# Reordering four VectorE steps and one GpSimd step in a software-pipelined ViT block

### Which function is being tuned?

```python
h = L0_tok(x)                       # patchify (1024 tokens x 768), linear to 192, layernorm
h = layernorm(h + L0_attn(h))       # 12 heads of 16, linear attention with elu+1 features and a gate
h = layernorm(h + L0_ffn(h))        # what follows is this line

def rmsnorm(x, g): return x * rsqrt(mean(x * x) + 1e-6) * g
def activation_quant(x):
    scale = 127.0 / maximum(max(abs(x)), 1e-5)
    return clip(round(x * scale), -128, 127) / scale
def bitlinear(x, w, g): return activation_quant(rmsnorm(x, g)) @ weight_quant(w).T

up, gate = split(bitlinear(x, w_in, g_in), 2)        # 192 -> 2 x 512
y = bitlinear(silu(gate) * up, w_out, g_out)         # 512 -> 192
```

### Which lines change?

No instruction is added, removed or altered; five steps move in the engines' lists. On POOL `gain_mid(4)` goes ahead of `last_rstd(1)`. On DVE `gain_in(3)` goes four steps up (ahead of `head_var(5)`), `last_norm(0)` goes ahead of `gain_in(7)`, `max_mid(4)` goes ahead of `attn_var(7)` and `max_in(7)`, and `last_norm(2)` goes up from behind `undo_in(7)` to right behind `max_mid(5)`. A helper of the PE block that nothing calls, `spin`, is deleted.

```diff
@@ POOL
             last_rstd(0)
+            gain_mid(4)
             last_rstd(1)
-            gain_mid(4)
             mid_roots(4)
@@ DVE
             scale_mid(0)
+            gain_in(3)
             head_var(5)
             inverse_mid(0)
             undo_mid(0)
             max_mid(1)
-            gain_in(3)
             swiglu(2)
@@ DVE
             inverse_mid(3)
+            last_norm(0)
             gain_in(7)
-            last_norm(0)
             undo_in(6)
             last_add(2)
             undo_mid(3)
+            max_mid(4)
             attn_var(7)
             max_in(7)
-            max_mid(4)
             scale_mid(4)
@@ DVE
             max_mid(5)
+            last_norm(2)
             scale_mid(5)
             undo_mid(4)
             inverse_mid(5)
             undo_in(7)
-            last_norm(2)
             last_add(4)
             last_mean(4)
             max_mid(6)
@@ PE
-            def spin(n):
-                pe.wait_ge(s["p_done"], TILES)
-                fill_in(0, n)
```

### What does the profiler show before the change?

One profiled execution on the slowest core, in us unless ns is written; L12 is line 12 of the kernel. 1 busy time (PEld: TensorE's weight loads), 2 busy tenths in 40 slices (PEclk: granted clock), 3 DMA queues, 4 the chain that ended last, 5 costly groups with the idle time before them and its releaser, 6 DMA issues. The chain is left out here.

```text
span 116.7 us, 4347 instructions
## 1 busy us (share of the span) xinstructions
PE 100.1 (86%) x1650; PEld 72.9 (62%) x1655; DVE 88.8 (76%) x307; ACT 86.4 (74%) x221; POOL 77.0 (66%) x110
## 2 busy tenths in 40 slices
PE   5999999999999999999999999798988895473320
PEld 2359985987996789977588677675774342221210
DVE  5238788658469685597897887998989899998661
ACT  0408235599986896979948898898979989999540
POOL 6850018255348539769768916999999999868421
PEclk9999999999999999999999999999999999999755
DMA  3999999950000000000000000000000001111112
GB/s 122 267 284 272 247 295 240 341 132 3 0 6 0 0 0 3 6 0 6 0 6 6 8 0 6 6 6 3 6 6 0 3 0 39 34 34 34 34 34 67
DMA packets 5385, 7.44 MB, mean 64 GB/s; under 512 B 819, under 2 KB 3893, under 8 KB 5366
## 3 DMA queue, kind: packets, MB, share of 16 engines
q1 hardware_dynamic: 5106, 6.59, 21.0%
q10 hardware_dynamic: 260, 0.59, 1.8%
HBM read 6.39 MB, written 0.79 MB: 62 GB/s over the span
## 5 line engine op out<-in xcount | busy, mean ns | idle before, releaser
L322 POOL TENSOR_TENSOR RO<-VO,neg_half 128x12 f32<-128x12 f32 x8 | 18.6, 2321 | 3.1 <-DVE VO L1042 3.1
L1390 PE MATMUL ps<-tokwT,xT 128*128 128x192 f32 x96 | 17.4, 329 | 0.0
L1390 PEld LDWEIGHTS ps<-tokwT,xT 128*128 128x128 f32 x96 | 15.5, 190 | 0.8 <-issue 0.3
L309 POOL TENSOR_TENSOR h<-st,half_pow 128x2 f32<-128x2 f32 x8 | 6.5, 816 | 10.6 <-DVE st L902 10.6
L304 POOL TENSOR_TENSOR st<-st,neg_half 128x1 f32<-128x1 f32 x8 | 5.2, 654 | 12.2 <-ACT junk L462 12.2
L1341 PE MATMUL ps<-fill 128*128 128x512 bf16 x29 | 10.0, 496 | 1.4 <-DVE fill L802 1.2
L335 POOL TENSOR_TENSOR x_in<-yf,gout_bc 128x512 f32<-128x512 f32 x8 | 10.3, 1288 | 0.5 <-DVE yf L1074 0.5
L1547 PEld LDWEIGHTS ps<-vaug,pT 32*32 32x32 f32 x768 | 7.4, 104 | 2.5 <-issue 1.9
L1547 PE MATMUL ps<-vaug,pT 32*32 32x17 f32 x768 | 8.3, 180 | 0.9 <-DVE vaug L1002 0.4
L327 POOL TENSOR_TENSOR st<-st,root_pow 128x3 f32<-128x3 f32 x8 | 7.3, 906 | 2.5 <-DVE st L1026 2.4
L343 POOL TENSOR_TENSOR st<-st,neg_half 128x1 f32<-128x1 f32 x8 | 4.6, 575 | 5.2 <-DVE st L1110 5.2
(11 more groups left out here) (249 smaller groups left out, 322.8 us busy)
## 6 DMA issues: line engine op xcount, KB each, us to landing
x_in<-in_x_dram SPq DMA_DIRECT2D x6, 512.0 KB, 9.1
win_s<-in_L_ffn_w_in_dram SPq DMA_DIRECT2D x1, 768.0 KB, 13.1
out_dram<-y SPq DMA_DIRECT2D x8, 96.0 KB, 1.6
tokw_a<-in_L_tok_W_dram ACTq DMA_DIRECT2D x1, 384.0 KB, 2.9
wr_a<-in_L_attn_Wqkv_dram SPq DMA_DIRECT2D x1, 288.0 KB
wout_a<-in_L_ffn_w_out_dram SPq DMA_DIRECT2D x1, 256.0 KB, 12.0
gout_bc<-in_L_ffn_g_out_dram SPq DMA_DIRECT2D x1, 256.0 KB, 5.9
tokw_b<-in_L_tok_W_dram ACTq DMA_DIRECT2D x1, 192.0 KB, 6.3
```

The source lines that it names most:

```text
L309: g.tensor_tensor(h[:, t, D + 1:D + 3], c(t, VE2, 2), half_pow[:, 0:2], ALU.pow).then_inc(s["r2"], 1)
L322: g.tensor_tensor(RO[:, t % 2, :], VO[:, t % 2, :], neg_half[:], ALU.pow).then_inc(s["ro"], 1)
L1390: ins = m.matmul(ps[:, 2 + t % 2, 0:D], xT[:, g, k, o:o + P], tokwT[:, k, :], start=(k == 0), stop=(k == KC - 1))
```

### What were the times without the change?

| | before |
|---|---|
| median of 3 runs | 118.57 us (118.41 to 119.15) |
| the profiled execution's own time | 118.41 us |
| its span | 116.7 us |
| DVE busy | 88.8 us (76%), 307 instructions |
| ACT busy | 86.4 us (74%), 221 instructions |
| POOL busy | 77.0 us (66%), 110 instructions |
| PE busy | 100.1 us (86%), 1650 matmuls |

### What did the forecast say?

GpSimd, nearly gapless from 74 to 98 us, then VectorE until swiglu(7) at 105.23, then tile 7's serial chain bound the kernel. Gains of 0.2 + 0.2 = 0.4 us off 118.57 gave 118.2 us, range 117.6 to 118.8.

### Faster or slower?

The edit cost 0.81% of the run time.

The changed kernel is slower: 119.47 us against 118.41 us (medians of 13 runs each), ratio 1.0081, 95% interval 1.0054 to 1.0107. The forecast was 118.2 us.

A forecast was written before the change was run, and what follows sets the result against it.

The forecast's parts named there:

- one serial chain of tile 7 sets the end: After swiglu(7) at 105.23 us: only tile 7's chain sets the end, so a move pays only by bringing swiglu(7) forward.
- Moving `gain_in(3)` into an idle 0.50 us of VectorE: While max_mid(1) waited for GpSimd: VectorE about 0.3 us ahead, but head_norm(5) then waits for GpSimd's roots; counted as nothing.
- Putting `gain_mid(4)` ahead of a power: GpSimd's list near 97 us: tile 4's gain ends some 0.58 us earlier, at 97.2, and max_mid(4) can start near 97.3.
- The earlier gain of tile 4: At scale_mid(4), 98.76 us: capped at 0.3 us because mid_roots(4) still ends at 98.44; counted as 0.2 us gained.
- may cost 0.1 to 0.2: VectorE's last_norm(0), moved up, must wait for GpSimd, taking 0.1 to 0.2 us off the 0.3 us cap.
- holds up tile 5's quantization by up to 0.4 us: last_norm(2), 0.66 us at 102.81, would stand before scale_mid(5) and delay tile 5 this much; net gain 0.2 us.
- releases `turn_z(5)` on TensorE: last_mean(4), behind last_norm(2) on VectorE, was said to release turn_z(5) and so ffn_up(7) and swiglu(7).
- frees tile 4's end by a few tenths: Gain from moving last_norm(2) away from ahead of last_add(4) and last_mean(4), up to what ffn_out(4) and swish(7) allow.
- The way named for a slower result: last_norm(0) and last_norm(2) stop VectorE's list while GpSimd works; final chain 0.6 us later, 119.2 us; chance of slower 0.05.

### Why was the prediction wrong?

The forecast was 118.2 us, a gain of 0.4 us on the 118.57 us of three runs; measured were 119.47 against 118.41 us, 0.8% slower (interval 0.54 to 1.07%).

The main cause of the measured outcome: the reordering put VectorE instructions inside GpSimd's 512-column multiplies, and each was held until the multiply ended. In the changed kernel's trace `last_norm(0)` took 1.35 us in place of 0.37 and `last_norm(2)` 1.39 in place of 0.66. A third, `gain_in(3)`, took 1.28 in place of 0.41, but that cost the end only about 0.1 us. The times that follow are counted from the start of `last_rstd(0)` on GpSimd, up to which the executions also differ for other reasons. The last tile's `swiglu`, from which the rest of the kernel is a fixed chain of 9.0 us, began at 9.87 us before and at 10.82 us after, a loss of 0.95 us.

- 0.59 us is that of `last_norm(2)`. Moved alone in the kernel before, it took 1.40 us, and the last `swiglu` came 0.59 us later; with it alone put back in the changed kernel, the last `swiglu` came 0.59 us earlier.
- The other 0.36 us was still there with `last_norm(2)` back, and goes back to `last_norm(0)`. With GpSimd's list alone put back, `last_norm(0)` at the same place in VectorE's list took 0.38 us, and `scale_mid(4)` and `scale_mid(5)` both came back by 0.33 us. Of that 0.18 us reached the last `swiglu`; the rest went on TensorE, which was at a lower granted clock there (0.55). The cost is not the full 1 us of the hold, as the new order also freed a step that had been held: `attn_var(7)`, 0.79 us long at 97.01 in the kernel before, took 0.21 us after it.

That it is the multiply that holds them, and not their place, is shown in three ways. With the neighbour on GpSimd a one-column power in place of the multiply, `last_norm(0)` took 0.38 us. With nothing moved and only GpSimd made to wait, both steps took 0.37 to 0.38 us. With nothing moved and their input in PSUM, they took 0.47 to 0.48 us inside the same multiplies.

These shares are read from single traces. The times show that the changed kernel is slower than before, but the intervals of the others are too wide to size the shares: 1.005 with `last_norm(2)` put back (1.0008 to 1.0093) covers 1.0081. The 1.0153 of the move alone holds more than this cause, as its trace had lost 1.48 us earlier, with a lower granted clock (0.62) on the way. And removing the holds did not bring the time back: with the two waits added on GpSimd the kernel still took 1.0064 of the kernel before (1.002 to 1.0108), and the last `swiglu` stood 0.54 us later than before. There VectorE was only 0.2 us behind the kernel before; the rest was TensorE at half its clock. With the input of both steps in PSUM the new order took 0.9899 of the kernel before and the old order 0.9906, which shows no cost of the order, but with intervals of 0.4 to 0.7% to either side that do not exclude 0.8%.

Point by point:

- From 105.23 on "one serial chain of tile 7 sets the end": right. It took 8.96 us before and 8.98 after.
- Moving `gain_in(3)` into an idle 0.50 us of VectorE is worth nothing: nearly right in size, wrong in reason. It did not fill the idle time in 0.3 us. It started beside `gain_mid(1)` and took 1.28 us. Its lasting cost was about 0.1 us: GpSimd's next wide root began at 81.54 in place of 81.26, and 0.16 of these 0.28 us were there ahead of the step. Where an execution ran later at that point it was hardly held (0.40 us with `last_norm(2)` put back, 0.43 with GpSimd's list put back).
- Putting `gain_mid(4)` ahead of a power makes it end 0.58 us earlier: right. The multiply began 0.52 us behind `last_rstd(0)` in place of 1.14, and ended 0.60 us earlier. But `max_mid(4)`, which was to start with it, stood behind the held `last_norm(0)` and began 0.14 us later than before.
- The earlier gain of tile 4 was capped at 0.3 us, of which moving `last_norm(0)` up "may cost 0.1 to 0.2": this step failed. The bringing forward of the multiply put it exactly beside `last_norm(0)`, and at `scale_mid(4)` the net was 0.35 us lost where 0.2 gained was forecast.
- "`last_norm(2)` took 0.66 us", moved up it "holds up tile 5's quantization by up to 0.4 us", a net gain of 0.2: this is the step that failed most. The 0.66 us was taken for the instruction's length. Other executions of that line take 0.37 us, so in the kernel before it was already held, by the last part of `gain_mid(6)` (102.08 to 103.34). Moving it up by 0.7 us moved it from the multiply's end to its start. It held up tile 5's quantization by about 1.15 us, and cost 0.59 us.
- `last_mean(4)` "releases `turn_z(5)` on TensorE and so `ffn_up(7)` and `swiglu(7)`", and the move "frees tile 4's end by a few tenths": this path was not the one that mattered. In the kernel before TensorE was done with `ffn_up(7)` at 105.02, and VectorE's own list came last, at 105.21. In the changed kernel `last_mean(4)` was done at 105.07 and `quant_mid(5)` on ScalarE at 105.31, so the delayed tile 5 released `turn_z(5)`. Tile 4's end was not freed either: with `last_norm(2)` moved alone, `last_mean(4)` began 0.43 us later.
- The way named for a slower result, 119.2 us by VectorE waiting while GpSimd works, had the right engines, but took the wait to be for a semaphore.

In the Trainium skill, the page "SBUF — State Buffer", section "Who interferes with whom", says that VectorE and GpSimd share one pair of SBUF ports as an exclusive lock, which a VectorE instruction needs if it has two SBUF inputs (against a GpSimd instruction that reads SBUF) or runs in a two-port mode (`tensor_scalar` can), and that whoever issues second is blocked for the whole of the other's instruction. With that rule the traces agree for the multiply: 1.28, 1.35, 1.39 and 1.40 us for steps that start within 0.2 us of it, 0.66 and 0.70 us for one that starts 0.7 us into it, 0.48 us for the one that reads PSUM. They do not bear it out for GpSimd's power instructions: `gain_in(4)`, with two SBUF inputs, took 0.34 us at 85.40 inside a power of 2.26 us at 84.59. Here the measurement decides.

What stays open: why the kernel before with the input of `last_norm(0)` and `last_norm(2)` in PSUM was 0.94% faster (0.4% by the medians of all runs), and what sets the lower granted clock that some executions show at 76 to 80 or 102 to 106 us. The latter stood in all four traces with the whole new order of VectorE and in none of the other four, so it may be a second cost of the order; that was not tested. In the changed kernel's own trace that clock (0.50 from 102.6 to 104 us) did not delay the last `swiglu`: the matmuls of `ffn_up(7)` took 0.38 us each, as before, and had waited for `quant_mid(5)`.

### What carries over to other kernels?

Before moving a VectorE step in a kernel where GpSimd does wide elementwise work, look at what GpSimd runs at the new place, and at each step's form: here SBUF-only instructions with two tensors, or 192 columns of `tensor_scalar`, were held, while reductions, one-column steps and steps with a PSUM input were not. Compare each row's duration with the shortest of its line: one that is well longer, with no idle bracket, may be a stall that no view of waits shows (here 0.51 to 1.40 us in place of 0.34 to 0.37). A length taken for an instruction's own may hold such a stall already, as the 0.66 us did here. Busy time that grows while the instructions stay the same is the quickest sign of it (88.8 to 90.5 us here).

### What did the runs show of the hardware?

- Which instructions were held by GpSimd's 128x512 multiply: `tensor_scalar` 128x192 SBUF to SBUF (0.37 us alone, up to 1.40), `tensor_tensor` with two SBUF inputs (0.34 alone, 1.28), and the small 128x4 one of L1026 (`attn_var`), with two SBUF tensors and a scalar. In the kernel before that last one, which takes 0.21 us elsewhere, was held until the multiply (96.50 to 97.78) ended:

```profile
97.01 0.79 DVE L1026 SCALAR_TENSOR_TENSOR st<-ka,st,kb 128x4 f32<-128x4 f32 x1
```

- Which were not: `tensor_scalar` from PSUM (0.47 to 0.48 us), steps with one input in PSUM and one in SBUF (`last_add` 0.42 us at 96.50 in the kernel before, 0.41 elsewhere), a reduction (0.35 us at 79.58, as elsewhere) and one-column steps. Beside GpSimd's powers neither `gain_in(4)` (0.34 us in one of 2.26 us) nor `last_norm(0)` (0.37 to 0.38 us) was held.
- A stall passes on. With `last_norm(0)` freed, the next instruction of the held kind, `gain_in(7)`, took 1.06 us in place of 0.35.
